# Moving the layer norm's work between engines in a fused attention and expert kernel

## The chip, the core and the metric

The kernel runs on one core of a Trainium2 chip. A core has TensorE (PE: matrix products into PSUM), VectorE (DVE), ScalarE (ACT), GpSimd (POOL) and SyncE (SP, which here only issues DMAs). The engines run their own instruction streams in order and meet at semaphores. GpSimd has no instruction here that touches PSUM. The time is the device time of one execution in microseconds, the median of the runs shown.

## The reference

A batch of 16 rows, each of 512 tokens with 128 features, all float32:

```
xn   = layernorm(x)                                   # mean and variance over the 128 features
attn = causal_attention(rope(xn @ Wq), rope(xn @ Wk), xn @ Wv) @ w_out   # 16 heads of 8
e    = argmax(xn.mean(tokens) @ Wr + br)              # one of 8 experts per row of the batch
ffn  = relu(xn @ W1[e] + b1[e]) @ W2[e] + b2[e]       # 128 -> 512 -> 128
out  = x + attn + ffn
```

## The kernel before

The kernel is a software pipeline over the batch. One call of `step(b)` on each engine does a piece of several rows of the batch at once: the scores, exponentials and value product of row b, the block maxima of row b+1, the feed-forward product of rows b+1 and b+2, the rotary projections of b+2 and b+3, the layer norm of b+4 and b+5, and the output product of row b-1. `has(k)` says whether row b+k exists. b runs from -1 to 16 (B is 16), after a `fill` that does the first rows' work without overlap.

A step is cut into 12 gaps (c = 0 to 11). On TensorE each gap holds three clusters of score products (kind "s", scores; kind "m", products for the block maxima), in slots that rotate over three PSUM buffers `ring_ps`, then one group of the value product (`pv`), then one "misc" product that uses the one bank `misc_ps`: projections, feed-forward, V, the transpose of x, the output product. Each misc product waits until the last user has read `misc_ps`. The order in all engines is written out by hand through `if c == ...` in each engine's `step`; nothing is planned at run time.

What the other engines do in a row, as far as the change touches it:

- **VectorE** reduces each "m" slot to block maxima (`block_maxima`, L1063; a slot's buffer is free after it), and does the rotary multiplications (L1099), the split of the maxima (L1086 to L1091), half of the copy of V out of `misc_ps` (`copy_v`, L1176, gap 5), the reciprocals of the softmax sums (L1138, gap 6), the layer norm's application (`ln_apply`, L1169, four operations, gap 7), the feed-forward bias (`add_bias`, L1184, gap 7, which frees `misc_ps`), the routing score (`router`, L1123, gap 8), the statistics of a later row (`ln_stats`, `ln_variances`, L1156 to L1163, gap 10) and the residual sum (`add_residual`, L1194, gap 10).
- **ScalarE** does the exponentials (L609), the other half of the copy of V (L637, gap 5), relu, and copies.
- **GpSimd** masks the diagonal blocks of the exponentials (`mask_group`, L490), takes a power for the standard deviation (`deviations`, L506, gap 0), rotates (`rotate`, L528), takes remainders for split products (L515, L519, L533, L538), takes the last part of the split maxima (`last_of_max`, L510), and multiplies the attention sums with their reciprocals (`normalise`, L524, gap 8, in front of that gap's masks).
- **SP** issues most DMAs in one queue. In a step: the maxima's rows, the value sums back from DRAM (`gather`), x for the residual, the q parts (`write_parts`, when GpSimd has cut them), the reciprocals (`write_recips`, when VectorE has taken them), x of row b+5 (`load_x`, L406), the reciprocals spread (`spread_recips`, L381), the q and k stacks, the output, and the experts' weights.

The first value group of a half (`pv`, gap 9 for the second half) waits for the masks of its group and also for a part of the split maxima and for the routing score, because all of these share the bank `pv_ps`. The last row has no round trip through DRAM: TensorE turns its sums into token order (`turn`, L836), VectorE normalises them (`normalise_last`, L1146 and L1148), TensorE turns them back (`turn_back`, L844), and the output product follows.

Of the kernel before, what the change touches and what calls it, by code (L numbers as in the profile page):

```python
# [5 lines left out]
def layernorm_attention_moe_kernel(  # L6
# [146 lines left out]
    with ctx:  # L153
# [10 lines left out]
        x_in = [sb(f"x_in{i}", [128, TT, D], fp32) for i in range(2)]  # L164
# [60 lines left out]
        x_loaded = [sem(f"x_loaded{i}") for i in range(2)]  # L225
# [87 lines left out]
        def _(sp):  # L313
# [90 lines left out]
            def load_x(b, par):  # L404
                sp.wait_ge(xnT_ps_done, at(1, b, 3, 0))
                sp.dma_start(x_in[1 - par][:, :, :], x_v[row(b, 5), :, :, :]).then_inc(x_loaded[1 - par], 16)  # L406

            def fill():
                load_x(-3, 1)
                load_experts(-3, 1)  # L410
                write_parts(-2, 0)
                write_parts(-2, 1)
                load_stack(-2, 2, 0, 0, 0, 0)
                load_stack(-2, 2, 0, 0, 0, 1)
                load_x(-2, 0)
                load_experts(-2, 0)

            def step(b, par, has):
# [15 lines left out]
                if has(5):  # L434
                    load_x(b, par)
# [18 lines left out]
        def _(pool):  # L454
# [49 lines left out]
            def deviations(b, off):  # L504
                pool.wait_ge(var_done, at(1, b, off, 0))
                pool.tensor_tensor(rstd[:, :], var_eps[:, :], minus_half[:, :], ALU.pow).then_inc(rstd_done, 1)  # L506

# [33 lines left out]
            def step(b, par, has):  # L541
                for c in range(GAPS):
# [15 lines left out]
                    if c == 8 and has(-1) and b != B:  # L558
                        normalise(b)
                    if c in GROUP_GAP and has(0):  # L560
                        mask_group(b, *GROUP_GAP[c])
                    if c == 1 and has(2):
                        rotate(b, 0)
                    if c == 3 and has(2):
# [5 lines left out]
                    if c == 8 and has(1):  # L570
                        last_of_max(b, 1, 0)

# [17 lines left out]
        def _(act):  # L590
# [41 lines left out]
            def copy_v(b, par):  # L632

                if b == -1:
                    act.wait_ge(pad_ready, 8)
                act.wait_ge(v_ps_done, at(1, b, 1, 0))
                nc.scalar.activation(v_pad[1 - par][64:128, :, :, 16:24],  # L637
                                     misc_ps[64:128, :].rearrange("k (j p d) -> k j p d", j=NBLK, d=DH),
                                     ACT.Copy).then_inc(v_done, 1)
# [32 lines left out]
            def fill():  # L672
# [11 lines left out]
                copy_v(-1, 1)  # L684

            def step(b, par, has):
                for c in range(GAPS):
# [50 lines left out]
        def _(pe):  # L738
# [158 lines left out]
            def transpose_x(b):  # L897
                pe.wait_ge(xn_done, at(TT, b, 3, TT - 1))
                for t in range(TT):
                    last = nc.tensor.transpose(misc_ps[:, 128 * t:128 * t + 128], x_in[1 - b % 2][:, t, :], ident[:, :])  # L900
# [18 lines left out]
            def misc(b, par, c, has):  # L919
# [53 lines left out]
                if c == 10 and has(-1):  # L973
# [40 lines left out]
            def step(b, par, has):  # L1014
                for c in range(GAPS):
# [15 lines left out]
                    if c == 1 and b == B:  # L1031
                        turn(1)
# [6 lines left out]
        def _(dve):  # L1039
# [112 lines left out]
            def ln_stats(b, off):  # L1152
                buf = (b + off) % 2
                dve.wait_ge(x_loaded[buf], 16 * ((b + off) // 2 + 1))
# [3 lines left out]
            def ln_variances(b, off):  # L1158
                for t in range(TT):
                    dve.wait_ge(stats_done, at(TT, b, off, t))  # L1160
                    nc.vector.bn_aggr(mean_var[:, t, :], stats[:, t, :]).then_inc(aggr_done, 1)
                dve.wait_ge(aggr_done, at(TT, b, off, TT - 1))
                nc.vector.tensor_scalar(var_eps[:, :], mean_var[:, :, 1], EPS, None, ALU.add).then_inc(var_done, 1)  # L1163

            def ln_apply(b, off):
                dve.wait_ge(rstd_done, at(1, b, off, 0))
                for t in range(TT):
                    tokens = x_in[(b + off) % 2][:, t, :]
# [3 lines left out]
            def copy_v(b, par):  # L1172
                if b == -1:
# [23 lines left out]
            def step(b, par, has):  # L1197
                for c in range(GAPS):
# [135 lines left out]
```

## Time and profile before

| what | us |
|---|---|
| median of 3 runs (645.14 to 646.75) | 645.95 |
| the profiled execution | 645.82 |
| its span in the trace | 643.9 |
| TensorE busy | 573.7 (89% of the span) |
| VectorE busy | 532.1 (83%) |
| GpSimd busy | 421.4 (65%) |
| ScalarE busy | 409.9 (64%) |

Busy time is the share of the span in which the profiler saw an instruction of an engine under way. The first 60 us fill the pipeline and the last 40 empty it; a step of the steady middle takes about 36 us. Every number in the text is read from this one profiled execution, unless it says otherwise.

### The profile page before, as it was taken

What the parts mean: (1) busy time and instruction counts of PE and PEld (TensorE: products, weight loads), DVE (VectorE), ACT (ScalarE), POOL (GpSimd) and SP (SyncE); (2) the same over time, 40 slices, a digit from 0 to 9 for tenths busy, and PEclk for the clock granted to TensorE, in tenths of its full rate; (3) what the DMA queues carried; (4) which work ended last, traced back from release to release, by engine and by line L of the source; (5) the groups of instructions that cost most, each with busy time, mean ns of one, the idle gap of its engine ahead of it and who ended that gap; (6) DMA issues with size and microseconds to landing.
All of it is one profiled execution on the core that took longest, in us unless ns stands there. A gap on an engine that the chain in (4) does not pass through costs nothing. (4 is left out here: it accounts for less than half of the span.)

```text
span 643.9 us, 23385 instructions
## 1 busy us (share of the span) xinstructions
PE 573.7 (89%) x9068; PEld 332.6 (52%) x9068; DVE 532.1 (83%) x1061; ACT 409.9 (64%) x530; POOL 421.4 (65%) x729
## 2 busy tenths in 40 slices
PE   3567899999999999999999999999999999999856
PEld 2343464655655465655655565655655565645323
DVE  4779889898989989898989989898989879787602
ACT  1322576767677676768677676758677776675771
POOL 3633485876767685877767685877767585854653
PEclk9686799999999999999999999999999999999987
DMA  4344344454545454364546454454545445352121
GB/s 141 82 127 117 90 116 128 117 144 124 144 121 164 129 146 140 104 167 123 146 111 176 127 144 137 132 140 119 148 119 158 130 130 150 108 148 71 51 57 33
DMA packets 90022, 79.83 MB, mean 124 GB/s; under 512 B 26158, under 2 KB 73774, under 8 KB 89902
## 3 DMA queue, kind: packets, MB, share of 16 engines
q1 hardware_dynamic: 82026, 69.96, 39.1%
q10 hardware_dynamic: 7888, 8.39, 3.8%
q8 instruction: 73, 1.20, 0.8%
q14 instruction: 35, 0.29, 0.1%
HBM read 52.40 MB, written 25.13 MB: 120 GB/s over the span
## 5 line engine op out<-in xcount | busy, mean ns | idle before, releaser
L1063 DVE TENSOR_REDUCE block_max<-ring_ps 128x16 f32<-128x1024 f32 x288 | 340.7, 1216 | 31.1 <-PE ring_ps L801 30.4
L609 ACT ACTIVATE probs<-ring_ps 128x1024 f32<-128x1024 f32 x288 | 283.9, 1024 | 114.5 <-PE ring_ps L762 112.6
L490 POOL TENSOR_SCALAR_AFFINE_SELECT probs<-probs 64x256 f32<-64x256 f32 x512 | 202.3, 412 | 91.4 <-ACT probs L609 67.1
L826 PE MATMUL pv_ps<-probs,v_pad 128*32 128x512 f32 (+7 forms) x2048 | 158.0, 415 | 11.6 <-POOL probs L490 10.1
L762 PE MATMUL ring_ps<-q_stack,k_stack 51*64 51x512 bf16 (+7 forms) x2048 | 115.9, 290 | 10.9 <-DVE block_max L1063 9.5
L801 PE MATMUL ring_ps<-k_stack,q_stack 48*64 48x512 bf16 (+7 forms) x2048 | 117.6, 290 | 0.0
L826 PEld LDWEIGHTS pv_ps<-probs,v_pad 128*32 128x32 f32 x2048 | 50.9, 109 | 87.3 <-issue 64.0
L792 PE MATMUL ring_ps<-mask 64*64 64x128 bf16 (+1 forms) x1152 | 68.8, 224 | 15.6 <-ACT probs L609 6.3
L629 ACT ACTIVATE hT<-misc_ps,b_sb 128x512 f32<-128x512 f32 x64 | 44.0, 687 | 52.3 <-PE misc_ps L864 51.6
L762 PEld LDWEIGHTS ring_ps<-q_stack,k_stack 51*64 51x64 bf16 x2048 | 48.5, 106 | 55.5 <-issue 46.0
L792 PEld LDWEIGHTS ring_ps<-mask 64*64 64x64 bf16 x1152 | 36.0, 106 | 59.1 <-issue 52.6
L882 PEld LDWEIGHTS misc_ps<-w_sb,hT 128*128 128x128 f32 x512 | 58.4, 192 | 6.7 <-issue 6.2
L882 PE MATMUL misc_ps<-w_sb,hT 128*128 128x128 f32 x512 | 61.4, 278 | 0.1
L801 PEld LDWEIGHTS ring_ps<-k_stack,q_stack 48*64 48x64 bf16 x2048 | 49.5, 110 | 2.0
L510 POOL TENSOR_TENSOR m_parts<-m_rest,m_parts 64x64 bf16<-64x64 f32 x32 | 9.6, 299 | 55.4 <-DVE m_parts L1091 53.4
L1169 DVE TENSOR_SCALAR x_in<-x_in,mean_var,rstd 128x128 f32<-128x128 f32 x64 | 43.6, 743 | 1.2 <-POOL rstd L506 1.2
L528 POOL TENSOR_TENSOR rope_a<-rope_a,rope_b 128x512 f32<-128x512 f32 x31 | 39.5, 1273 | 4.9 <-DVE rope_b L1099 1.2
L538 POOL TENSOR_TENSOR parts<-rope_b,parts 128x512 bf16<-128x512 f32 x31 | 35.9, 1159 | 6.5 <-ACT parts L661 4.2
L661 ACT ACTIVATE parts<-rope_a 128x512 bf16<-128x512 f32 x32 | 20.0, 626 | 30.2 <-POOL rope_a L528 30.2
L533 POOL TENSOR_TENSOR rope_b<-rope_a,parts 128x512 f32<-128x512 f32 x31 | 36.0, 1162 | 2.7 <-ACT parts L661 0.7
L862 PE MATMUL misc_ps<-xnT_hi,w_hi 128*128 128x512 f32 x64 | 33.0, 516 | 4.2 <-DVE ffn L1184 3.5
L519 POOL TENSOR_TENSOR xnT_lo<-xnT,xnT_hi 128x512 fp32r<-128x512 f32 x16 | 20.6, 1289 | 16.3 <-ACT xnT_hi L666 16.3
(80 smaller groups left out, 666.8 us busy)
## 6 DMA issues: line engine op xcount, KB each, us to landing
w_sb<-in_L_ffn_W_dram SPq DMA_DIRECT2D x32, 256.0 KB, 2.9
pv_dram<-pv_sb ACTq DMA_DIRECT2D x30, 256.0 KB
q_parts_dram<-parts SPq DMA_DIRECT2D x32, 192.0 KB, 2.8
k_parts_dram<-parts SPq DMA_DIRECT2D x32, 192.0 KB, 2.8
q_stack<-q_parts_dram SPq DMA_DIRECT2D x64, 96.0 KB
k_stack<-k_parts_dram SPq DMA_DIRECT2D x64, 96.0 KB
x_in<-in_L_attn_x_dram SPq DMA_DIRECT2D x16, 256.0 KB, 3.3
q_stack<-q_parts_dram SPq DMA_DIRECT2D x64, 64.0 KB
```

Of the source, the lines that this page charges most:

```text
L490: pool.affine_select(out=view, in_=view, compare_op=ALU.is_ge, fill=0.0, base=0, pattern=[[0, view.shape[1]], [1, KB]], channel_multiplier ...
L528: pool.tensor_tensor(rope_a[:, qk, :], rope_a[:, qk, :], rope_b[:, qk, :], ALU.add)\
L533: pool.tensor_tensor(rope_b[:, qk, :], rope_a[:, qk, :], parts[:, qk, 0, :], ALU.subtract)\
L609: nc.scalar.activation(probs[:, k % 9, :], scores_buf(k)[:, :], ACT.Exp, scale=SCALE)\
L629: nc.scalar.activation(hT[:, c, :], misc_ps[:, :], ACT.Relu, bias=b1_sb[par][:, c:c + 1])\
L762: last = nc.tensor.matmul(scores_buf(k)[64 * r:64 * r + 64, BANK * g + col:BANK * g + col + S - KB * j], k_stack[par][heads, c + KB * j:c ...
L792: nc.tensor.matmul(ps[64 * r:64 * r + 64, diag[0]:diag[-1] + 1:step, :], mask[rows_g, 0, 0:KB], mask[rows_g, 1, 0:n * KB].rearrange("k (a ...
L801: last = nc.tensor.matmul(max_buf(k)[64 * r:64 * r + 64, BANK * g + col:BANK * g + col + width], q_stack[1 - par][heads, c + width - KB:c ...
L826: last = nc.tensor.matmul(pv_ps[32 * p:32 * p + 32, KB * j:S], v_pad[par][:, j, PH * half + p, :], probs[:, ch, col:col + S - KB * j], sta ...
L882: last = nc.tensor.matmul(misc_ps[:, 128 * t:128 * t + 128], hT[:, c, 128 * t:128 * t + 128], w2_sb[1 - par][:, c, :], start=(c == 0), sto ...
L1063: nc.vector.tensor_reduce(block_max[:, k // 9, k % 9, :], max_buf(k)[:, :].rearrange("q (a c) -> q a c", c=KB), AX.X, ALU.max).then_inc(bl ...
L1169: nc.vector.tensor_scalar(tokens, tokens, mean_var[:, t, 0:1], rstd[:, t:t + 1], ALU.subtract, ALU.mult).then_inc(xn_done, 1)
```

## The change

x has four buffers in place of two, and a load waits for the transposition of the row that used the buffer four rows ago. In the fill the loads of rows 2 and 3 stand ahead of the first expert's. GpSimd adds the constant to the variance itself (in `deviations`), and from the first step on it applies the layer norm (four `tensor_scalar` operations, in gap 1 behind `rotate`); VectorE keeps this only in the fill. VectorE's statistics move from gap 10 to gap 7, behind the row maxima and ahead of the bias, in the same step that issues the load of that row. VectorE copies both halves of V (the first time ScalarE does). `normalise` stands behind the masks and the last part of the maxima in gap 8. For the row before the last, `normalise`, the output product and the residual sum move into the last step (b = 16): GpSimd normalises there first, TensorE makes the output product between the last value group and `turn(1)`, VectorE adds the residual behind `normalise_last(1)`.

```diff
-        x_in = [sb(f"x_in{i}", [128, TT, D], fp32) for i in range(2)]
+        x_in = [sb(f"x_in{i}", [128, TT, D], fp32) for i in range(4)]
...
+            def load_x(b, off):
+                if later(v := at(1, b, off - 4, 0)):
+                    sp.wait_ge(xnT_ps_done, v)
+                buf = (b + off) % 4
+                sp.dma_start(x_in[buf][:, :, :], x_v[row(b, off), :, :, :]).then_inc(x_loaded[buf], 16)
...
             def fill():
-                load_x(-3, 1)
+                load_x(-3, 5)
+                load_x(-3, 6)
                 load_experts(-3, 1)
...
-                load_x(-2, 0)
...
             def deviations(b, off):
+                pool.wait_ge(aggr_done, at(TT, b, off, TT - 1))
+                pool.tensor_scalar(var_eps[:, :], mean_var[:, :, 1], EPS, None, ALU.add).then_inc(var_done, 1)
                 pool.wait_ge(var_done, at(1, b, off, 0))
...
+            def ln_apply(b, off):
+                pool.wait_ge(rstd_done, at(1, b, off, 0))
+                for t in range(TT):
+                    tokens = x_in[(b + off) % 4][:, t, :]
+                    pool.tensor_scalar(tokens, tokens, mean_var[:, t, 0:1], rstd[:, t:t + 1],
+                                       ALU.subtract, ALU.mult).then_inc(xn_done, 1)
...
             def step(b, par, has):          # GpSimd
+                if b == B:
+                    normalise(B - 1)
...
-                    if c == 8 and has(-1) and b != B:
-                        normalise(b)
                     if c in GROUP_GAP and has(0):
                         mask_group(b, *GROUP_GAP[c])
                     if c == 1 and has(2):
                         rotate(b, 0)
+                    if c == 1 and has(4):
+                        ln_apply(b, 4)
...
                     if c == 8 and has(1):
                         last_of_max(b, 1, 0)
+                    if c == 8 and has(-1) and b < B - 1:
+                        normalise(b)
...
                     if c == 5:                # ScalarE
...
-                        if has(1) and b != -1:
-                            copy_v(b, par)
...
-                if c == 10 and has(-1):       # TensorE
+                if c == 10 and has(-1) and b != B - 1:
...
                     if c == 1 and b == B:
+                        pe.wait_ge(out_done, B - 2)
+                        project_out(B - 1)
                         turn(1)
...
             def ln_variances(b, off):       # VectorE
+                if later(v := at(TT, b, off - 1, TT - 1)):
+                    dve.wait_ge(xn_done, v)
...
-                nc.vector.tensor_scalar(var_eps[:, :], mean_var[:, :, 1], EPS, None, ALU.add).then_inc(var_done, 1)
...
-                nc.vector.tensor_copy(v_pad[1 - par][0:64, :, :, 0:8],
-                                      misc_ps[0:64, :].rearrange("k (j p d) -> k j p d", j=NBLK, d=DH))\
-                  .then_inc(v_done, 1)
+                for r in range(2):
+                    nc.vector.tensor_copy(v_pad[1 - par][64 * r:64 * r + 64, :, :, 16 * r:16 * r + 8],
+                                          misc_ps[64 * r:64 * r + 64, :].rearrange("k (j p d) -> k j p d", j=NBLK, d=DH))\
+                      .then_inc(v_done, 1)
...
                     if c == 1 and b == B:
                         normalise_last(1)
+                        add_residual(B - 1)
...
                     if c == 7:
                         if has(1):
                             row_maxima(b, 1, 0)
-                        if has(4):
-                            ln_apply(b, 4)
+                        if has(5):
+                            ln_stats(b, 5)
+                            ln_variances(b, 5)
                         if has(1) and b != -1:
                             add_bias(b, par)
...
-                        if has(5):
-                            ln_stats(b, 5)
-                            ln_variances(b, 5)
-                        if has(-1):
+                        if has(-1) and b != B - 1:
                             add_residual(b)
```

## Rows read from the trace of the kernel before

**Rows 1.** windows: stretch, length, busy PE, PEld, DVE, ACT, POOL, clock, DMA, GB/s

```profile
300.00:400.00 100.00, 95.18 (x1549) 56.15 (x1545) 92.02 (x186) 68.79 (x90) 73.13 (x123) 1.00 0.50 140
```

**Rows 2.** waits of TensorE, 90 to 540 us: total, times, longest

```profile
PE ring_ps L762 <- DVE block_max L1063: 5.0, 11, 0.5
...
PE misc_ps L862 <- DVE ffn L1184: 3.5, 11, 0.3
...
PE pv_ps L826 <- POOL probs L490: 3.4, 10, 0.4
...
PE ring_ps L792 <- ACT probs L609: 2.7, 11, 0.3
...
PE pv_ps L826 <- DVE route L1123: 0.7, 2, 0.4
```

**Rows 3.** timeline of TensorE, 340 to 378: start, us, what [idle before]

```profile
342.57 3.84 PE L882 MATMUL misc_ps<-w_sb,hT 128*128 128x128 f32 x32
...
347.80 0.50 PE L862 MATMUL misc_ps<-xnT_hi,w_hi 128*128 128x512 f32 x1 [0.32 <-DVE ffn L1184]
...
350.08 1.07 PE L826 MATMUL pv_ps<-probs,v_pad 128*32 128x512 f32 x8 [0.36 <-POOL probs L490]
```

**Rows 4.** timeline of VectorE, the same stretch

```profile
344.07 3.07 DVE L1169 TENSOR_SCALAR x_in<-x_in,mean_var,rstd 128x128 f32<-128x128 f32 x4
...
347.06 0.68 DVE L1184 TENSOR_TENSOR ffn<-misc_ps,b_sb 128x512 f32<-128x512 f32 x1
...
349.65 0.17 DVE L1123 SCALAR_TENSOR_TENSOR route<-pv_ps,br_sb 1x8 f32<-1x8 f32 x1
...
354.31 0.84 DVE L1156 BATCH_NORM_STATS2 stats<-x_in 128x6 f32<-128x128 f32 x4
...
355.78 0.68 DVE L1194 TENSOR_TENSOR out_sb<-misc_ps,resid 128x512 f32<-128x512 f32 x1
...
376.26 0.54 DVE L1138 RECIPROCAL recip<-recip 128x64 f32<-128x64 f32 x1
```

**Rows 5.** timeline of VectorE and TensorE in the first row

```profile
40.33 0.68 DVE L1176 COPY v_pad<-misc_ps 64x512 f32<-64x512 f32 x1 [1.32 <-PE misc_ps L890]
...
56.38 1.52 DVE L1169 TENSOR_SCALAR x_in<-x_in,mean_var,rstd 128x128 f32<-128x128 f32 x4
...
66.92 0.41 PE L762 MATMUL ring_ps<-q_stack,k_stack 51*64 51x512 bf16 x4 [2.95 <-DVE block_max L1063]
```

**Rows 6.** timeline of ScalarE, GpSimd and TensorE at the end

```profile
619.07 4.73 ACT L609 ACTIVATE probs<-ring_ps 128x1024 f32<-128x1024 f32 x5
...
624.42 1.26 POOL L524 TENSOR_TENSOR numer<-numer,denom 128x512 f32<-128x512 f32 x1 [5.51 <-DMA denom<-pv_dram]
...
627.38 1.94 PE L826 MATMUL pv_ps<-probs,v_pad 128*32 128x448 f32 x16 [5.78 <-POOL probs L490]
...
629.24 1.87 PE L915 MATMUL misc_ps<-w_out_sb,numer 128*128 128x128 f32 x8
...
635.19 0.66 PE L836 MATMUL ring_ps<-ident,pv_sb 128*128 128x128 f32 x4 [0.72 <-ACT pv_sb L618]
```

**Rows 7.** timeline of ScalarE, 340 to 378 us

```profile
375.23 0.59 ACT L637 ACTIVATE v_pad<-misc_ps 64x512 f32<-64x512 f32 x1
```

**Rows 8.** timeline of SP's queue, 336 to 380 us

```profile
341.46 0.60 SPq L406 DMA_DIRECT2D x_in<-in_L_attn_x_dram  x1
...
377.07 0.62 SPq L374 DMA_DIRECT2D pv_dram<-recip  x1
```

**Rows 9.** source view of the loads of x (L406, fourteen)

```profile
DMA to landing us min/median/max: 2.9/3.3/5.3
```

**Rows 10.** timeline of GpSimd, 340 to 378 us

```profile
366.10 0.30 POOL L510 TENSOR_TENSOR m_parts<-m_rest,m_parts 64x64 bf16<-64x64 f32 x1 [3.25 <-DVE m_parts L1091]
```

**Rows 11.** groups by line on GpSimd: xcount | busy, mean ns | idle before

```profile
L490 POOL TENSOR_SCALAR_AFFINE_SELECT probs<-probs 64x256 f32<-64x256 f32 x512 | 202.3, 412 | 91.4 <-ACT probs L609 67.1 <-POOL probs L490 1.3
...
L528 POOL TENSOR_TENSOR rope_a<-rope_a,rope_b 128x512 f32<-128x512 f32 x31 | 39.5, 1273 | 4.9 <-DVE rope_b L1099 1.2
```

More of the change, by code:

```diff
@@ L224, in layernorm_attention_moe_kernel @@
         half_ready = sem("half_ready")
-        x_loaded = [sem(f"x_loaded{i}") for i in range(2)]
+        x_loaded = [sem(f"x_loaded{i}") for i in range(4)]
         res_loaded = sem("res_loaded")
@@ L402, in load_experts @@
                       .then_inc(expert_loaded, 16)
-            def load_x(b, par):
-                sp.wait_ge(xnT_ps_done, at(1, b, 3, 0))
-                sp.dma_start(x_in[1 - par][:, :, :], x_v[row(b, 5), :, :, :]).then_inc(x_loaded[1 - par], 16)
+            def load_x(b, off):
[3 more added lines that the diff above has]
+                sp.dma_start(x_in[buf][:, :, :], x_v[row(b, off), :, :, :]).then_inc(x_loaded[buf], 16)
             def fill():
-                load_x(-3, 1)
+                load_x(-3, 5)
+                load_x(-3, 6)
                 load_experts(-3, 1)
@@ L434, in step @@
                 if has(5):
-                    load_x(b, par)
+                    load_x(b, 5)
                 if has(-1) and b != B:
@@ L630, in relu, with copy_first_v @@
                   .then_inc(relu_done, 1)
[L632 to L639, printed above, removed]
+            def copy_first_v():
+                act.wait_ge(pad_ready, 8)
+                act.wait_ge(v_ps_done, 1)
+                for r in range(2):
+                    nc.scalar.activation(v_pad[0][64 * r:64 * r + 64, :, :, 16 * r:16 * r + 8],
+                                         misc_ps[64 * r:64 * r + 64, :].rearrange("k (j p d) -> k j p d", j=NBLK, d=DH),
+                                         ACT.Copy).then_inc(v_done, 1)
             def copy_xnT(b, par):
@@ L683, in fill @@
                     relu(-2, 2, 0, c)
-                copy_v(-1, 1)
+                copy_first_v()
             def step(b, par, has):
@@ L899, in transpose_x @@
                 for t in range(TT):
-                    last = nc.tensor.transpose(misc_ps[:, 128 * t:128 * t + 128], x_in[1 - b % 2][:, t, :], ident[:, :])
+                    last = nc.tensor.transpose(misc_ps[:, 128 * t:128 * t + 128], x_in[(b + 3) % 4][:, t, :], ident[:, :])
                 last.then_inc(xnT_ps_done, 1)
@@ L1152, in ln_stats @@
             def ln_stats(b, off):
-                buf = (b + off) % 2
-                dve.wait_ge(x_loaded[buf], 16 * ((b + off) // 2 + 1))
+                buf = (b + off) % 4
+                dve.wait_ge(x_loaded[buf], 16 * ((b + off) // 4 + 1))
                 for t in range(TT):
@@ L1161, in ln_variances @@
                     nc.vector.bn_aggr(mean_var[:, t, :], stats[:, t, :]).then_inc(aggr_done, 1)
-                dve.wait_ge(aggr_done, at(TT, b, off, TT - 1))
-                nc.vector.tensor_scalar(var_eps[:, :], mean_var[:, :, 1], EPS, None, ALU.add).then_inc(var_done, 1)
             def ln_apply(b, off):
@@ L1167, in ln_apply @@
                 for t in range(TT):
-                    tokens = x_in[(b + off) % 2][:, t, :]
+                    tokens = x_in[(b + off) % 4][:, t, :]
                     nc.vector.tensor_scalar(tokens, tokens, mean_var[:, t, 0:1], rstd[:, t:t + 1],
@@ L1172, in copy_v @@
             def copy_v(b, par):
-                if b == -1:
+                if b == 0:
                     dve.wait_ge(pad_ready, 8)
                 dve.wait_ge(v_ps_done, at(1, b, 1, 0))
-                nc.vector.tensor_copy(v_pad[1 - par][0:64, :, :, 0:8],
-                                      misc_ps[0:64, :].rearrange("k (j p d) -> k j p d", j=NBLK, d=DH))\
-                  .then_inc(v_done, 1)
+                for r in range(2):
+                    nc.vector.tensor_copy(v_pad[1 - par][64 * r:64 * r + 64, :, :, 16 * r:16 * r + 8],
+                                          misc_ps[64 * r:64 * r + 64, :].rearrange("k (j p d) -> k j p d", j=NBLK, d=DH))\
+                      .then_inc(v_done, 1)
             def add_bias(b, par):
@@ L1272, in fill @@
                 add_bias(-1, 1)
-                copy_v(-1, 1)
                 ln_stats(-2, 5)
```

## The prediction, made before the changed kernel had been run

> **What bounds the kernel now.** I read the windows first. In the steady middle TensorE is busy 95.2 of 100 us at a granted clock of 1.00 (its 2.4 GHz level), VectorE 92, GpSimd 73, ScalarE 69 [rows 1]. TensorE is the bound, and the most that any change of the other engines can give there is the missing 4.8%. The second view is what TensorE waits for between 90 and 540 us [rows 2]: four waits that come back once a step (about 36 us): 0.47 us on the block maxima, 0.32 on the feed-forward bias, 0.36 put down to GpSimd's masks, 0.25 on ScalarE's exponentials. Together 1.4 us a row. Two of them need a look at the timelines.
>
> The bias wait: the second feed-forward product ends at 342.57 + 3.84 = 346.41, VectorE is free for the bias only at 347.06, because the four normalisations of x run from 344.07 to 347.06 ahead of it [rows 3, 4]. TensorE then starts 0.32 late. The "mask" wait at 350.08: the masks that this product needs were done long before; what else it waits for is the routing score, which VectorE started at 349.65 [rows 3, 4]. So it hangs on the same VectorE queue, 3.0 us behind the start of the bias. Both waits are one lateness of VectorE in gap 7.
>
> The block-maximum wait lies behind gap 10, where VectorE runs the statistics of a later row from 354.31 to 355.78 between two block maxima [rows 4].
>
> Ends of the run: in the first row TensorE waits 2.95 us for VectorE at 66.92 [rows 5]; in the last row it waits 5.78 us at 627.38, since GpSimd sat until 624.42 in front of the normalisation of the sums (its DMA had not landed) with the masks of the last half queued behind [rows 6].
>
> **The change part by part**, against the profiled execution: 645.82 us, span 643.9, so 1.9 lies around the span; it is 0.13 under the median of 645.95.
>
> *V copied by VectorE alone.* ScalarE loses one copy a row, 0.59 us in front of the exponentials of gap 6 [rows 7]. TensorE's 0.25 wait is on just these, so it goes: 2.7 us in all [rows 2]. VectorE gets a second copy of 0.68 (the length of its first, [rows 5]). The block maximum behind it and the reciprocal at 376.26 move back by about 0.6. No wait of TensorE on that maximum shows between gaps 5 and 7, so the copy is covered; if the cover were too short it would cost up to 0.6 a row. The reciprocal is covered less: it ends at 376.80, SP writes it out at 377.07 and issues the load of x right behind [rows 4, 8]. So the load moves back by 0.6 less the 0.2 or 0.3 that SP lagged, about 0.4.
>
> *Statistics in gap 7.* Gap 10 loses about 1.5 us. VectorE then waits for the output product instead and reaches the last block maxima 0.8 us earlier, more than the 0.47. Worth 5.0 us in all [rows 2]. Nothing else is late there: the output, the next stores and SP's loads behind them come earlier.
>
> *x normalised by GpSimd, and the load of x.* VectorE's gap 7 loses 3.0 us and gains 1.2 (the statistics without the added constant). With no wait the bias could follow the product at once. But the x that the statistics read is loaded in the same step: issued at 341.46 for a step whose VectorE queue is ready at 344.07, that is 2.6 us behind the issue [rows 4, 8], now 2.2. Landing takes 2.9 to 5.3 us, median 3.3 [rows 9]. So VectorE stands still in front of the statistics by 0.7 to 3.1 us and everything behind it in its queue stands too: the bias, the block maximum, the split of the maxima, the routing score; TensorE waits for those. With the stall w the bias starts w + 1.24 behind 344.07, and not before 2.1 (product's end, ScalarE's 0.25 taken off); TensorE is held if it starts later than 2.4. For w up to 1.1 (median landing) there is no bias wait and 0.06 of the routing wait stays. For the slower half, mean landing 4.2, w is 2.0, the bias wait 0.85, and the routing wait stays at 0.36. Of eleven rows six at 0.06 and five at 1.21 make 6.4 us, against 3.5 + 3.4 + 0.7 (two that the view names by the routing score itself) = 7.6 before [rows 2]. Gain 1.2. Bounds: all early 0.7 (gain 6.9), all at the slowest landing 2.3 a row, 25 (loss 18). I take the middle, since the landings seen spread that way.
>
> *The four operations on GpSimd.* None like them is in the trace. One operation of 256 columns with one input takes 0.41, one of 512 columns with two 1.27 [rows 11]. Ours has 128 columns and one input; half of 0.41 is the lower end, 1.27 the upper. I take 0.41, the nearer row, 1.6 for four, and 0.3 for the constant that GpSimd now adds itself. They stand between the rotation and the last part of the maxima, where GpSimd idles 3.25 us before 366.10 [rows 10]. Hidden; at the upper end, 1.27 each, 5.1 us, they overrun by 1.9. The lower end is not a gain, for GpSimd bounds nothing there. The Trainium skill (GPSIMD Engine Reference, 4.1 Engine selection) speaks against such a move: plain elementwise work belongs on VectorE, GpSimd being about half as fast with two inputs. By that, twice VectorE's 3.07 us would be an estimated 6.1 us, past the idle stretch by 2.9 and on the side of the slower rival below. It also says that with one input GpSimd is roughly at line rate, and with that the 0.41 of rows 11 agrees.
>
> *Sums normalised behind gap 8's masks.* In the middle nothing waits for it: the output product comes 5 us later. It lets the masks go first. *Last row's masks first.* This is the largest single piece. Without the wait GpSimd can mask as the five exponentials from 619.07 to 623.80 come: four operations at 0.41 [rows 11] are 1.7, so the groups end at 621.8, 623.5, 625.5, and with the last pair 626.5. The last value product ends at 627.3, the copy behind it about 0.6. The output product of row 14 now stands in front of the last transposes; its sums are normalised at 626.5 to 627.8, it takes 1.2 (1.87 at the lower clock, as now), so these transposes start at about 629.1 instead of 635.19 [rows 6]. Gain 6.1, taken as 6.0; with the slower product 5.4. The adding of row 14's output moves between the last two steps of VectorE and lies beside the turning back of the rows.
>
> *Start of the run.* In the first row VectorE sets the pace. It loses the copy (0.68) and the idle 1.32 in front, of which the first maxima leave 1.5 us to gain, and the normalisation of 1.52 [rows 5]: 3.0, about the 2.95 that TensorE waits at 66.92. Bounds 2 and 3.4. *Four x buffers* and two loads moved ahead at the start only free SP, nothing waits on them.
>
> Sum: 2.7 + 5.0 + 1.2 + 6.0 + 3.0 = 17.9. 645.8 - 17.9 = 627.9; I say 628.
>
> **The rivals.**
> *x lands early in every row* (as the fastest landing did): the gap 7 waits shrink to 0.7, 5.7 more, 622. For it: half the rows are nearly there. Against: landings over 4 us.
> *x lands late in every row*, mean 4.2: 11 x 1.21 = 13.3 against 7.6, so minus 5.7 instead of plus 1.2: 635. For it: the load is issued later and used three gaps earlier, and it shares its queue with the writes of q.
> *The small waits come back elsewhere*: TensorE's order is fixed over many semaphores, and a removed 0.25 or 0.47 may turn up at the next one. Then start and end alone gain, 9.0: 637. Against: VectorE falls by 2.5 us a row and nobody else is near.
> *Slower: the normalisation overruns GpSimd's idle stretch.* At 1.27 apiece the masks, the cutting of q and so SP's write of q, the reciprocals and the load of x all come about 1.4 later, and VectorE stalls in gap 7 by as much: six rows at 1.7 and five at 2.6, with 0.6 a row for a late mask, 30 against 7.6; 22 lost against 16.7 gained, 651. It decides from about 1.15 us apiece. Against: 0.41 for twice the columns.
>
> **How the numbers follow.** The forecast 0.55, x early 0.12, x late 0.17, waits that come back 0.10, overrun 0.06. A measurement of this kernel can tell 0.3% (2 us) from no change. Faster takes the first four but for 0.03 of the slowest landings in every row, which would give back all: 0.91; same 0.03; slower 0.06. Range: 621 to 637 holds the forecast, the early case, and most of the late and the returning ones.
>
> **What would show it.** Right: the last transposes start 6 us earlier against the end of row 14, the 5.78 wait is gone; no wait of 0.47 on block maxima behind gap 10 and none of 0.25 on the exponentials; four operations on GpSimd of 0.2 to 0.45 each; VectorE idle before the statistics for the DMA of x by 0.5 to 3 us, and TensorE's bias wait only in the rows where that is long. Wrong: GpSimd's operations over 1 us, the bias wait in every row, or a new wait of TensorE at 0.3 us or more a row.

## The result and the profile after

The changed kernel takes 627.99 us (median of 4 runs, 627.03 to 631.47); the kernel before took 645.55 beside it (4 runs). The ratio is 0.9736, 95% interval 0.9695 to 0.9776: faster by 17.6 us. The forecast was 628. The profiled execution took 627.66 with a span of 625.9, against 645.82 and 643.9. The total came out as forecast, but not by the sum that was forecast: GpSimd's operations cost twice their price, the start and the x term gained more than forecast, and a wait that the prediction had left out took back some 6 us in the middle and 2.5 near the end.

A mark that both traces share splits the gain: the transposition of x in gap 6, once a step. The first of step 0 moved from 86.4 to 81.0, the thirteenth from 520.8 to 507.1.

| stretch | before | after | gain | predicted |
|---|---|---|---|---|
| start to the transposition of step 0 | 86.4 | 81.0 | 5.4 | 3.0 |
| twelve steps | 434.4 | 426.1 | 8.3 | 8.9 |
| the rest | 123.1 | 118.8 | 4.3 | 6.0 |

The windows of the same 100 us as in [rows 1], after (stretch, length, busy PE, PEld, DVE, ACT, POOL, clock, DMA, GB/s):

```profile
300.00:400.00 100.00, 96.49 (x1576) 54.52 (x1576) 84.84 (x162) 67.64 (x87) 81.72 (x142) 0.98 0.49 140
```

VectorE fell from 92 to 85, GpSimd rose from 73 to 82, TensorE gained 1.3 only, and its clock is no longer 1.00. What TensorE waits for in the middle (90 to 525 us; total, times, longest) answers [rows 2]:

```profile
PE misc_ps L875 <- DVE ffn L1201: 2.8, 5, 1.2
PE ring_ps L805 <- DMA k_stack<-k_parts_dram: 2.2, 2, 1.8
PE pv_ps L839 <- DVE route L1138: 1.7, 5, 0.5
PE ring_ps L805 <- issue: 1.2, 2, 0.7
PE ring_ps L775 <- issue: 0.5, 2, 0.2
PE pv_ps L839 <- POOL probs L492: 0.3, 1, 0.3
PE ring_ps L805 <- ACT probs L625: 0.2, 1, 0.2
```

The block maxima (5.0 before) are gone and the exponentials are down from 2.7 to 0.2. Bias, routing and mask lines are down from 7.6 to 4.8, now in six steps of twelve, in five of them longer. New are the two lines on L805 and the one on L775 that name the load of the k stacks or "issue": 3.9 us, at the first products of a step (below, the k waits). One of them in TensorE's timeline (start, us, what, idle before):

```profile
382.01 0.22 PE L805 MATMUL ring_ps<-mask 64*64 64x64 bf16 x4 [1.85 <-DMA k_stack<-k_parts_dram]
...
383.64 1.94 PE L839 MATMUL pv_ps<-probs,v_pad 128*32 128x320 f32 x16
...
400.11 1.07 PE L839 MATMUL pv_ps<-probs,v_pad 128*32 128x320 f32 x16
```

and the windows around it:

```profile
379.00:383.00 4.00, 2.02 (x21) 0.96 (x20) 1.32 (x2) 1.88 (x3) 3.07 (x5) 1.00 0.71 205
383.00:387.00 4.00, 4.00 (x51) 1.57 (x53) 2.69 (x11) 1.05 (x2) 2.69 (x4) 0.57 0.38 117
```

The wait of 1.85 us is followed by 4 us at a granted clock of 0.57, that is mostly at the 1.2 GHz level, in which sixteen products take 1.94 in place of 1.07. That is another 1.7 (0.43 of 4), an estimate from the clock. The step is 38.69 us long; an undisturbed one is 34.57.

Where the late k comes from stands in SP's queue (start, us, what), after:

```profile
363.88 0.54 SPq L374 DMA_DIRECT2D pv_dram<-recip  x1
364.47 0.61 SPq L408 DMA_DIRECT2D x_in<-in_L_attn_x_dram  x1
367.34 0.54 SPq L381 DMA_DIRECT2D denom<-pv_dram  x1
367.98 2.01 SPq L351 DMA_DIRECT2D q_stack<-q_parts_dram  x3
370.04 1.31 SPq L336 DMA_DIRECT2D k_parts_dram<-parts  x2
371.45 2.23 SPq L351 DMA_DIRECT2D q_stack<-q_parts_dram  x3
373.88 4.00 SPq L355 DMA_DIRECT2D k_stack<-k_parts_dram  x6
```

Between the load of x and `spread_recips` (L381) SP stands still for 2.3 us in this step (1.45 in the mean of twelve), until the reciprocals that it has just written have landed. Behind it in the same queue stand the q stacks, the write of k and the k stacks. By the median the k stacks are issued 9.84 us after the transposition, 9.34 before; but in five steps of twelve they are issued 11.2 us or more after it, and four of these five have the four longest k waits (0.39, 1.85, 0.58 and 0.66). The queue's waits over the same stretches, before (90 to 540):

```profile
SPq L445 <- DVE out_sb L1194: 29.9, 12, 3.4
SPq L335 <- POOL parts L538: 22.5, 12, 3.4
SPq L381 <- DMA pv_dram<-recip: 14.8, 12, 2.8
...
SPq L374 <- DVE recip L1138: 0.2, 1, 0.2
```

and after (90 to 525):

```profile
SPq L335 <- POOL parts L549: 29.2, 12, 4.0
SPq L381 <- DMA pv_dram<-recip: 17.4, 12, 2.8
SPq L447 <- DVE out_sb L1211: 6.9, 7, 2.9
...
SPq L374 <- DVE recip L1153: 4.9, 10, 0.6
```

The wait for the output (L445, now L447) is SP's slack: work is done and SP is early. It fell from 29.9 to 6.9 over twelve steps. It was eaten by GpSimd's parts (22.5 to 29.2), by the reciprocals (0.2 to 4.9, since VectorE takes them 0.84 us later behind its second copy of V: 1.43 instead of 0.59 after the transposition), and by their landing (14.8 to 17.4); besides, a shorter step leaves SP less time.

### The profile page after: what moved, and what is told of

Read it like the earlier page. It is cut to its first block and busy times, and to the rows that moved or that the text cites. A ratio compares the mean times of both kernels' runs of the same rounds, so it can differ in the third digit from the quotient of the medians.

```text
span 625.9 us, 23400 instructions
## 1 busy us (share of the span) xinstructions
PE 568.4 (91%) x9068; PEld 326.6 (52%) x9068; DVE 499.2 (80%) x1007; ACT 399.2 (64%) x516; POOL 466.0 (74%) x797
## 5 line engine op out<-in xcount | busy, mean ns | idle before, releaser
L775 PE MATMUL ring_ps<-q_stack,k_stack 51*64 51x512 bf16 (+7 forms) x2048 | 115.3, 289 | 8.1 <-DVE block_max L1078 3.6
L814 PE MATMUL ring_ps<-k_stack,q_stack 48*64 48x512 bf16 (+7 forms) x2048 | 116.0, 288 | 0.0
L805 PE MATMUL ring_ps<-mask 64*64 64x128 bf16 (+1 forms) x1152 | 68.2, 224 | 13.7 <-DVE block_max L1078 4.7
L775 PEld LDWEIGHTS ring_ps<-q_stack,k_stack 51*64 51x64 bf16 x2048 | 46.8, 105 | 52.7 <-issue 43.8
L805 PEld LDWEIGHTS ring_ps<-mask 64*64 64x64 bf16 x1152 | 35.3, 106 | 55.9 <-issue 48.0
L516 POOL TENSOR_SCALAR x_in<-x_in,mean_var,rstd 128x128 f32<-128x128 f32 x52 | 40.8, 797 | 0.0
L1114 DVE TENSOR_TENSOR rope_b<-misc_ps,sinT 128x512 f32<-128x512 f32 x28 | 19.2, 687 | 12.2 <-PE misc_ps L877 12.2
L875 PE MATMUL misc_ps<-xnT_hi,w_rope_hi 128*128 128x512 f32 x56 | 28.2, 504 | 0.0
```

Of the source, the lines that this page charges most:

```text
L516: pool.tensor_scalar(tokens, tokens, mean_var[:, t, 0:1], rstd[:, t:t + 1], ALU.subtract, ALU.mult).then_inc(xn_done, 1)
L775: last = nc.tensor.matmul(scores_buf(k)[64 * r:64 * r + 64, BANK * g + col:BANK * g + col + S - KB * j], k_stack[par][heads, c + KB * j:c ...
L805: nc.tensor.matmul(ps[64 * r:64 * r + 64, diag[0]:diag[-1] + 1:step, :], mask[rows_g, 0, 0:KB], mask[rows_g, 1, 0:n * KB].rearrange("k (a ...
L814: last = nc.tensor.matmul(max_buf(k)[64 * r:64 * r + 64, BANK * g + col:BANK * g + col + width], q_stack[1 - par][heads, c + width - KB:c ...
L875: nc.tensor.matmul(ps, w_hi, xnT_hi[par][:, :], start=True, stop=False)
```

## The experiments

After the first reading two theories stood for what is left in the middle. One: x lands too late in the slow rows, and the bias and routing waits are the whole loss. The other: SP's queue became the late one, behind the second copy of V and the wait for the reciprocals; freeing x alone will only show its waits more. Ratios are to the kernel before, with 95% intervals.

**x loaded a step ahead.**

```diff
-                if has(5):
-                    load_x(b, 5)
+                if has(6):
+                    load_x(b, 6)
```

> The load of x is issued one step earlier (row b+6 at the place where row b+5 was); nothing else moves. Theory A (x lands late and holds VectorE in gap 7): VectorE's 13.7 us of waiting before the statistics go, and with them TensorE's waits on the bias (2.8 us) and on the routing score (1.7 us); about 4.5 us faster than the changed kernel, 623.5. Theory B (SP's chain of stack loads is the new bound, so that a freed wait only reappears at the start of the next step, where TensorE waits for the k stack): the bias and routing waits go too, but the waits on the k stack grow by as much, 627 to 628.

Measured 626.95 us, 0.9705 [0.9681, 0.9729]: 1.0 less, within the uncertainty. In its profile the twelve steps take 422.6 us, 3.5 less than in the changed kernel, and the start 2.3 more. All of TensorE's waits in the same stretch:

```profile
PE ring_ps L806 <- issue: 2.9, 2, 2.3
PE ring_ps L776 <- issue: 2.0, 5, 0.9
PE ring_ps L806 <- DMA k_stack<-k_parts_dram: 1.1, 2, 0.6
```

Bias and routing waits are gone, and the k waits rose from 3.9 to 6.0. So part of what VectorE had cost is now lost to SP.

**The reciprocals spread behind the first q stack.**

```diff
+                if has(2):
+                    load_stack(b, 2, 0, par, at(SLOTS, b, 0, 8), 0, (0,))
                 if has(-1) and b != B:
                     spread_recips(b)
                 if has(2):
-                    load_stack(b, 2, 0, par, at(SLOTS, b, 0, 8), 0, (0,))
```

> SP issues the spread of the reciprocals behind the first q stack loads in place of ahead of them; SP waits there for the written reciprocals (23.9 us over the run in the changed kernel). Theory B (that wait delays the stack loads, and these make TensorE wait at the start of a step: 0.3 to 1.9 us in seven steps, some 5 us with the one of 1.5 in the next to last row): these waits go, 4 to 5 us faster, 623. Theory A (the k stack waits are chance, the x load is all): no change within 1 us, and waits on the k stack stay.

Measured 621.69 us, 0.9613 [0.9591, 0.9634]: 6.3 less than the changed kernel. In its profile the twelve steps take 420.8 us, 5.3 less, and the rest 116.3 in place of 118.8. SP now issues something while the reciprocals are on their way:

```profile
366.34 0.60 SPq L408 DMA_DIRECT2D x_in<-in_L_attn_x_dram  x1
367.15 2.02 SPq L351 DMA_DIRECT2D q_stack<-q_parts_dram  x3
369.28 0.57 SPq L381 DMA_DIRECT2D denom<-pv_dram  x1
```

and TensorE's waits in the middle are those on VectorE alone, with no line for k:

```profile
PE misc_ps L876 <- DVE ffn L1202: 3.0, 5, 1.0
PE pv_ps L840 <- DVE route L1139: 1.0, 4, 0.4
PE pv_ps L840 <- POOL probs L493: 0.5, 2, 0.3
```

The k stacks are issued 9.8 us after the transposition at the latest, where it was 11.8. This settles the cause of the new waits: nothing else was edited.

**Both edits** (the two diffs above together).

> Both edits. If both theories hold, the gains add: TensorE keeps neither the bias and routing waits nor those on the k stack, about 9 us faster, 619. If only one holds, 623; if the middle is bound by TensorE's own instructions beyond this, steps of about 34.5 us everywhere, as the best steps of the changed kernel have.

Measured 617.06 us (5 runs, 614.74 to 618.89), 0.9555 [0.9535, 0.9575]: 10.9 less than the changed kernel, where the two alone gave 1.0 and 6.3. In its middle the view of TensorE's waits is empty, and the window reads

```profile
300.00:400.00 100.00, 99.31 (x1654) 58.06 (x1653) 88.02 (x178) 70.89 (x93) 85.70 (x145) 1.00 0.50 141
```

with TensorE at 99.3 where it was 95.2 [rows 1]. The twelve steps take 415.5 us (from 81.3 to 496.8), 18.9 or 4.4% less than before, near the 4.8% that [rows 1] left to be had. The excess over the sum of the two, 3.6 us by the medians, is about what the intervals of the four kernels leave open. In the twelve steps of the profiles the two alone gave 3.5 and 5.3, both 10.6. That each late thing hid part of the other's price is seen in the waits rather than in the times: without the waits on VectorE the k waits rose from 3.9 to 6.0. This version beats both kernels.

**V copied by two engines again** (ScalarE takes back the second half in gap 5).

```diff
+                        if has(1) and b != -1:      # ScalarE
+                            copy_v(b, par)
...
-                for r in range(2):                  # VectorE
+                for r in range(1):
```

> The second half of V is copied by ScalarE again, in gap 5, as before the change; all else as changed. By the prediction's step (ScalarE's copy delays the exponentials, TensorE waits 0.25 a step) 2.7 to 3 us slower, 631, with that wait back in every step. By theory B the reciprocals come 0.6 us earlier, SP's chain too, and the waits on the k stack (some 5 us) go: the sum is 2 us faster or no change, 626 to 628.

Measured 629.31 us, 0.9734 [0.9718, 0.9750]: no difference that the intervals can tell. One wait was traded for another:

```profile
PE ring_ps L813 <- ACT probs L625: 7.8, 24, 0.5
PE misc_ps L883 <- DVE ffn L1209: 2.9, 5, 0.9
```

The k lines are gone, as theory B expected of reciprocals that end at 0.59 after the transposition again. The exponentials' wait is back at nearly three times its size: the 0.25 of before, and in each step a second one of 0.2 to 0.5 some 0.9 us earlier that was not there before, 7.8 us in 24 waits. What makes the second one is not shown. So in the changed kernel this part earns more than the 2.7 forecast, and pays for it in SP's queue.

**The normalisation on VectorE, in gap 7, with the statistics in gap 10, as before** (GpSimd still adds the constant).

```diff
-                    if c == 1 and has(4):           # GpSimd
-                        ln_apply(b, 4)
...
-                        if has(5):                  # VectorE, gap 7
-                            ln_stats(b, 5)
-                            ln_variances(b, 5)
+                        if has(4):
+                            ln_apply(b, 4)
```

> VectorE applies the layer norm in gap 7 again and takes the statistics in gap 10, as before the change; GpSimd keeps the added constant, and V, the x buffers and the last row stay as changed. The prediction puts 5.0 us on the statistics' move and 1.2 on the layer norm's: 6 to 7 us slower than the changed kernel, 634, with TensorE's 0.47 on block maxima and 0.32 on the bias back in every step. If the gain of the middle came from elsewhere (V's copy alone): within 2 us of the changed kernel.

Measured 630.61 us, 0.9761 [0.9745, 0.9777]: 2.6 more, where 6 to 7 were expected; the intervals overlap. The k waits are 3.3 us (3.9 in the changed kernel) and stand where the dots are:

```profile
PE misc_ps L873 <- DVE ffn L1199: 5.6, 12, 0.7
PE pv_ps L837 <- DVE route L1136: 2.9, 10, 0.4
...
PE ring_ps L773 <- DVE block_max L1076: 0.7, 2, 0.4
```

Bias and routing waits come back in nearly every step, but the 5.0 on block maxima come back as 0.7 only. So the 5.0 were not the price of the statistics' place alone. What keeps the wait away is the added constant, as the two timelines of VectorE show. Before, it stands between the statistics and the residual sum [rows 4]:

```profile
355.47 0.42 DVE L1163 TENSOR_SCALAR var_eps<-mean_var 128x4 f32<-128x4 f32 x1
```

and in this kernel it is gone from there:

```profile
346.26 0.84 DVE L1169 BATCH_NORM_STATS2 stats<-x_in 128x6 f32<-128x128 f32 x4
...
347.31 0.65 DVE L1209 TENSOR_TENSOR out_sb<-misc_ps,resid 128x512 f32<-128x512 f32 x1
```

Both reach the statistics 0.50 us behind the start of the output product, so V's copies do not matter here. The next block maximum starts, by the median, 2.56 us behind it before, 2.13 in this kernel, and 1.80 in the changed one. So 0.43 of the 0.47 needed come from the constant, and the statistics' place adds 0.33.

**The last row as before.**

```diff
-                if b == B:                          # GpSimd
-                    normalise(B - 1)
...
+                    if c == 8 and b == B - 1:
+                        normalise(b)
```

(and the output product of row 14 and the adding of its residual back in gap 10)

> The next to last row's normalisation, output product and residual sum are back in the last full step, normalisation ahead of the masks; all else as changed. The prediction puts 6.0 us on this part (6.8 by the two profiles' stretch behind the last scores): 634 to 635, with TensorE's wait of 5 to 6 us on the masks back. The rival, that a last row otherwise faster lands its DMA early enough: under 2 us slower.

Measured 632.43 us, 0.9809 [0.9773, 0.9845]: 4.4 more by the medians, where 6 to 7 were expected, and the interval just touches that of the changed kernel; in the profiles the stretch behind the thirteenth transposition is 124.64 instead of 118.79, 5.85 more. The old wait stands in TensorE's timeline again, as in [rows 6]:

```profile
614.27 1.94 PE L839 MATMUL pv_ps<-probs,v_pad 128*32 128x448 f32 x16 [5.48 <-POOL probs L492]
```

**GpSimd's operations doubled** (each of the four once more, into a scratch tile).

```diff
+                for t in range(TT):
+                    pool.tensor_scalar(x_twice[:, t, :], x_in[(b + off) % 4][:, t, :], mean_var[:, t, 0:1],
+                                       rstd[:, t:t + 1], ALU.subtract, ALU.mult)
```

> GpSimd does the four operations of the layer norm twice, the first time into a tile that nothing reads; 6.3 us in place of 3.13 in gap 1. By the prediction's slower rival (an overrun of GpSimd's idle stretch pushes the masks, the cutting of q, SP's write of q and the load of x): about 3 us of work beyond what is left idle, 2 us and more a step over 12 steps, 645 to 655, with VectorE waiting longer for x and TensorE waiting for masks in gaps 3 to 5. If GpSimd has slack behind gap 1 that takes it up: within 5 us, 628 to 633.

Measured 664.75 us, 1.0285 [1.0239, 1.0330]: slower than the kernel before, and 10 us above the 645 to 655 expected. TensorE's largest wait, 90 to 540:

```profile
PE pv_ps L843 <- POOL probs L493: 22.5, 12, 2.5
```

Once GpSimd overruns by this much, its masks are late in every step, by 1.9 us where the slower rival had 0.6. The rival's other and larger half does not show: VectorE waits 14.3 us for x before the statistics (13.7 in the changed kernel), and TensorE waits 1.9 for the bias (2.8). So an overrun costs through the masks, and the price per step was mis-sized.

**Constants in place of mean and deviation.**

```diff
-                    pool.tensor_scalar(tokens, tokens, mean_var[:, t, 0:1], rstd[:, t:t + 1],
+                    pool.tensor_scalar(tokens, tokens, 0.0, 1.0, ALU.subtract, ALU.mult)
```

> The four operations on GpSimd use the constants 0 and 1 in place of the row's mean and deviation, so x goes through unnormalised from the fourth row on; it prices the operation alone. If the operands read from SBUF make the 0.80 us of one operation, it falls to 0.2 to 0.45 us, as the prediction took it from the mask's row; if two operations on a float32 tile cost that much anyway, it stays at 0.7 to 0.8. The time of the whole: within 2 us of the changed kernel either way, since the operations lie in idle time.

This kernel leaves out the normalisation. One run, 624.24 us, 3.8 under the changed kernel's median; five runs of one and the same kernel lie further apart than that (623.42 to 632.66, the late load below), so nothing is read from it. The operation in the groups by line (xcount | busy, mean ns), here and in the changed kernel:

```profile
L516 POOL TENSOR_SCALAR x_in<-x_in 128x128 f32<-128x128 f32 x52 | 32.2, 647 | 1.1
```

```profile
L516 POOL TENSOR_SCALAR x_in<-x_in,mean_var,rstd 128x128 f32<-128x128 f32 x52 | 40.8, 797 | 0.0
```

Reading the two factors from memory is 0.15 of the 0.80 us; the rest is the operation itself, a little under the 0.7 to 0.8 expected for that case.

**The start.** Two more edits ask why it gained 5.4. First, the second load of x in the fill put back behind the first expert and the stacks:

```diff
                 load_x(-3, 5)
-                load_x(-3, 6)
                 load_experts(-3, 1)
...
                 load_stack(-2, 2, 0, 0, 0, 1)
+                load_x(-3, 6)
```

> One part undone: in the fill the second of the two loads of x that the change put ahead of the first expert's loads goes back behind them. Question: the start gained 5.4 us (first row's transposition 86.4 to 81.0) where 3.0 was predicted, and 2.0 of it is there before the changed steps begin, at the second transposition of the fill (23.25 to 21.26). Theory A, the engines' order: GpSimd now adds the constant to the variance, which shifts its next operation behind the start of VectorE's rotation, so that the rotation takes 0.69 instead of 1.55; then the load's place changes nothing: second transposition at 21.3 +- 0.3, the rotation 0.7, the first row's transposition at 81.0 +- 0.3, total as after. Theory B, the loads' order: with x in front, what ScalarE and GpSimd wait for in the fill lands later or earlier; then the second transposition goes back towards 23.2, the rotation towards 1.5, and the total is up to 2 us longer. Mixed: something between.

Step 0's transposition stood at 81.0 as without the edit, the second of the fill at 20.94 (21.26 without the edit, 23.25 in the kernel before). That run took 623.42 us; four more of the same kernel followed:

> The same kernel as fill_load_late, now timed, since its single run (623.42) lies 3.6 below the lowest of the changed kernel although its start is no earlier (first row's transposition at 81.0 in both). Theory A: the load's place in the fill is worth nothing by itself; the single run had small waits for k by chance, and the median is 625 to 629. Theory C: the load in front of the stacks sets a delay going that lasts through the run (the first q stack later, so everything of SP's a little later); then the median is 622 to 624.5, and the waits for the k stacks in the middle are again fewer than after's.

Measured 629.54 us (4 runs), 0.9767 [0.9728, 0.9806]: no difference from the changed kernel that the intervals can tell, and the single 623.42 was chance. With the two edits from above, and both loads of x in the fill (rows 3 and 4 of the batch) behind the stacks:

> x loaded a step ahead and the reciprocals' spreading behind the first q stack, as in ahead_and_spread, and both loads of x in the fill behind the stacks. Theory A: nothing left to gain, the steps are at 34.6 already: 616 to 618, as ahead_and_spread (617.06). Theory C: the start or the steps give some more: 612 to 615.

615.72 us, 0.9535 [0.9505, 0.9564]; not to be told from the 617.06. Second, VectorE adds the constant to the variance again:

```diff
-                pool.tensor_scalar(var_eps[:, :], mean_var[:, :, 1], EPS, None, ALU.add).then_inc(var_done, 1)
...
+                nc.vector.tensor_scalar(var_eps[:, :], mean_var[:, :, 1], EPS, None, ALU.add).then_inc(var_done, 1)
```

> One part undone: VectorE adds the constant to the variance again, in place of GpSimd. Theory A (the engines' order in the fill: GpSimd's added operation is what lets VectorE's rotation start first): the second transposition of the fill goes back from 20.9 to 21.3 to about 23.2, the rotation of VectorE from 0.69 back to 1.5, its normalisation from 1.9 to 3.0, as in [rows of before] 23.25. Rival: the order came from something else in the fill, and the second transposition stays at 21 to 21.3. The total as after within the spread of single runs (624 to 631); VectorE's queue in gap 7 is longer by some 0.3 us a row, so bias waits are 0.2 longer in the rows that have one.

One run, 632.04 us. VectorE's timeline in the fill, in the changed kernel (rotation, normalisation):

```profile
18.56 0.69 DVE L1121 TENSOR_TENSOR rope_a<-rope_a,rope_b 128x512 f32<-128x512 f32 x1
19.17 1.94 DVE L1185 TENSOR_SCALAR x_in<-x_in,mean_var,rstd 128x128 f32<-128x128 f32 x4
```

and with the constant on VectorE:

```profile
18.62 1.55 DVE L1119 TENSOR_TENSOR rope_a<-rope_a,rope_b 128x512 f32<-128x512 f32 x1
20.10 1.94 DVE L1185 TENSOR_SCALAR x_in<-x_in,mean_var,rstd 128x128 f32<-128x128 f32 x4
```

The rotation is back at 1.55 and the second transposition at 22.2: half of the way to the 23.25 of before, so this part of the expectation holds by half. The other half is the normalisation, 1.94 in both and 2.98 before; what shortened it isn't shown.

## Why the prediction was right in its total and wrong in its parts

**V copied by VectorE.** Right that the exponentials' wait goes (2.7 to 0.2) and that the copy itself is covered. What follows is the step that failed: the prediction carried the later reciprocals to one DMA, the load of x ("about 0.4"; measured 0.53, 1.51 to 2.04 after the transposition), and put nothing on the rest of that queue. `spread_recips` waits behind it for their landing, and q and k stand behind that. The k stacks became the late thing: 3.9 us of waits and 1.7 of lower clock behind the longest. The rival of waits that come back elsewhere was right in kind: 5.6 of what the middle had gained came back, not all of it as priced. Its sign, "a new wait of TensorE at 0.3 us or more a row", is in the trace (3.9 over twelve steps).

**Statistics in gap 7.** The wait on block maxima is gone (5.0), and VectorE reaches them 0.76 us earlier (2.56 to 1.80 behind the output product's start), as forecast with 0.8; but 0.43 of it is the added constant, which alone nearly covers the 0.47. "The output, the next stores and SP's loads behind them come earlier" holds: by the median, the output's store is issued 15.5 us after the transposition in place of 16.6, and the experts' weights behind it at 17.1 in place of 18.3. The late k stacks stand ahead of the output in SP's queue, not behind it.

**x and the bias.** Gain forecast 1.2, measured 2.8 (7.6 to 4.8). The mechanism held: VectorE stands before the statistics for the load of x, up to 2.4 us, and the bias waits occur in the five rows whose load took 3.7 us or longer and in none with 3.4 or less. Only its size was too large: the slow rows, five as assumed, lose 0.9 each (2.8 + 1.7 over five), not 1.21, and of the early ones one loses 0.3 on a mask and the others nothing, not 0.06 each.

**GpSimd's operations.** Forecast 0.41 each, measured 0.797 (52 of them, 787 to 814 ns): the term mis-sized by a factor of two. With 3.13 us for four and 0.23 for the constant, the idle stretch of 3.25 was used up. In eight of the eleven steps from 81 us on that have the four, the last part of the maxima starts straight behind them, 0.27 to 1.01 us after VectorE has delivered, where an idle GpSimd follows within 0.1; in the timeline of GpSimd:

```profile
349.74 3.15 POOL L516 TENSOR_SCALAR x_in<-x_in,mean_var,rstd 128x128 f32<-128x128 f32 x4
352.85 0.30 POOL L521 TENSOR_TENSOR m_parts<-m_rest,m_parts 64x64 bf16<-64x64 f32 x1
```

So "hidden" was wrong by up to 0.9 us a step. TensorE hardly felt it (0.3 on one mask in twelve steps); the q parts are written 0.2 later by the median, which is among what SP's queue lost. The bound of 1.27 held, and the price from which the rival decides lay 0.35 above the truth, nearer than the 0.06 given to it suggests.

The chosen row was a mask of 256 columns. A better one was in the trace of before, hidden in a mean: [rows 4] shows VectorE's four in 3.07 us, but the view of that line alone (min/median/max) reads

```profile
L1169 DVE TENSOR_SCALAR x_in<-x_in,mean_var,rstd x64: 316/345/1348, 6.4 to 491.1; 128x128 f32<-128x128 f32 x64
```

In each step two of the four took 0.34 and two 1.3. The Trainium skill (GPSIMD Engine Reference, 4.1 Engine selection) puts GpSimd at about half of VectorE's speed with two inputs, and calls one input roughly line-rate. The prediction set the first against the 3.07 and got 6.1 for four; set against the 0.345, it is an estimated 0.69 apiece. Measured were 0.797 apiece, 2.3 times VectorE's 0.345, and with one input: here the Trainium skill's figure for two inputs is the nearer one, and the one for a single input doesn't hold.

**The last row.** The wait of 5.78 is gone, and what is left of it (0.42 twice, the first at 610.80 not shown here, 0.17 and 0.86) is in TensorE's timeline of after:

```profile
612.64 1.07 PE L839 MATMUL pv_ps<-probs,v_pad 128*32 128x384 f32 x16 [0.42 <-POOL probs L492]
...
614.47 1.71 PE L839 MATMUL pv_ps<-probs,v_pad 128*32 128x320 f32 x24 [0.17 <-POOL probs L492]
617.03 1.13 PE L928 MATMUL misc_ps<-w_out_sb,numer 128*128 128x128 f32 x8 [0.86 <-POOL numer L535]
```

The last transposes start 8.0 us behind the next to last scores (618.00 and 609.97) in place of 14.0 (635.19 and 621.19): the 6.0 forecast. Undoing it cost 5.85 by the profiles. The stretch as a whole gained only 4.3: from these scores on, it is 6.8 shorter (22.7 to 15.9), and 2.5 longer ahead of them. There TensorE waits 1.52 at 560.19 with nothing but "issue" named, at the first products of a row, the place of the k waits in the middle, and the next sixteen products take 1.93 in place of 1.07. With the reciprocals spread behind the first q stack the rest is 2.5 shorter again (116.3), which points to the same cause.

**The start.** Forecast 3.0 with bounds 2 and 3.4, measured 5.4. Of the excess 2.0 is in the fill, which the prediction took as unchanged. The rest isn't firm: with the same fill, other versions reach that transposition anywhere from 81.0 to 83.8, so 5.4 is the upper end of what the changed start gives. The granted clock goes with it: between 60 and 80 us it is 1.00 in this profile and 0.88 to 0.95 in the other profiles that get there by 81.4, but 0.74 to 0.83 in those that take 82.0 to 83.8, and 0.81 in the kernel before. Apart from the kernel with GpSimd's operations doubled (87.9), the runs at a clock like that of before gained 2.6 to 4.4, around the 3.0 forecast.

Sum of the errors against the forecast: start +2.4, middle -0.6, end -1.7. They cancel to 0.1 by luck and not by reasoning. The account is not complete: TensorE's listed waits fell by 7.0 us (15.9 to 8.9), the lower clock takes back 1.7, and the twelve steps gained 8.3, so some 3 us of the middle stand in no listed wait.

## What to carry to other kernels

When work leaves the engine that is waited for, follow every DMA queue that hangs on the moved instructions past the first transfer: list what stands behind each wait in that queue, and compare it with the queue's slack (here the wait for the output, 29.9 us over twelve steps, which a loss of some two microseconds a step used up). Two late things can hide part of each other's price: with x freed alone the k waits rose from 3.9 to 6.0 us. Before taking a duration from a group's mean, look at its smallest, median and largest: VectorE's 0.77 was twice 0.34 and twice 1.3.

## What the hardware showed that was not expected

GpSimd's two-step operation on 128 columns takes 0.797 us, as much as two of its masks of 256 columns (0.41), and 0.647 with constants for its factors.

VectorE and GpSimd lengthen each other, and which of them pays goes by which starts first. In the fill VectorE's rotation takes 0.69 us where it starts at 18.56, ahead of GpSimd's subtraction at 18.69, and 1.55 where it starts at 18.62, behind the one at 18.48. The first order leaves GpSimd's at 1.57, the second at 1.16. The Trainium skill (SBUF — State Buffer, Who interferes with whom) describes it so: a VectorE instruction with two inputs in SBUF contends with a GpSimd instruction that reads SBUF, over ports that the two share, and who blocks goes by the order of issue. These rows agree, with an exchange of 0.86 us on one side for 0.41 on the other. That the 1.3 us normalisations of before are the same thing is argued from the 1.29 and 1.27 us operations that GpSimd ran beside them, not tested by itself.
